# First attention of a four-layer model on one core: four sequences under way with two PSUM banks each, and the inverse sums applied to the values

**Trace summary.** How to read it: one execution, slowest core, us unless ns; L and a number is a source line. 1 busy time by engine, 2 the same in 40 slices (tenths; PEclk the granted TensorE clock), 3 DMA queues, 4 the chain that set the end, 5 groups by cost and what they waited for, 6 DMA issues and landing times. The chain is left out here.

```text
span 10754.1 us, 230083 instructions
## 1 busy us (share of the span) xinstructions
PE 8971.1 (83%) x100055; PEld 6474.4 (60%) x100055; DVE 8436.9 (78%) x11449; ACT 4719.5 (44%) x8947; POOL 3865.2 (36%) x1555
## 2 busy tenths in 40 slices
PE   5665687899999999999999488888888888879967
PEld 3443232366666666666666377777777777746525
DVE  4558767888778888877878499999999999877532
ACT  4431223355555555555555244444444444412232
POOL 0000000122222222222322188888888888700000
PEclk8775787899999999999999799999999999889977
DMA  0000000111111111111111000000000000134400
GB/s 10 1 3 0 4 0 0 34 25 27 37 27 39 25 27 38 25 39 26 27 28 24 18 1 1 1 1 1 1 1 1 1 1 1 22 81 95 84 4 10
DMA packets 160385, 213.15 MB, mean 20 GB/s; under 512 B 52283, under 2 KB 76745, under 8 KB 158540
## 3 DMA queue, kind: packets, MB, share of 16 engines
q1 hardware_dynamic: 159372, 198.42, 7.9%
HBM read 100.77 MB, written 3.15 MB: 10 GB/s over the span
## 5 line engine op out<-in xcount | busy, mean ns | idle before, releaser
L1634 POOL TENSOR_TENSOR E<-K,X 128x2048 f32<-128x2048 f32 (+9 forms) x768 | 2722.5, 3575 | 664.4 <-DVE EV L1667 345.6
L1323 POOL TENSOR_TENSOR B<-raw,rot 128x512 f32<-128x512 f32 x768 | 1138.6, 1505 | 2821.6 <-DVE raw L1361 2821.6
L1618 ACT ACTIVATE E<-E 128x512 f32<-128x512 f32 (+63 forms) x4096 | 1354.9, 407 | 1681.9 <-DVE E L1658 1681.9
L1557 PE MATMUL ps<-ident,E 128*128 128x128 f32 (+15 forms) x10240 | 1375.6, 290 | 449.7 <-ACT E L1618 448.3
L1557 PEld LDWEIGHTS ps<-ident,E 128*128 128x128 f32 (+15 forms) x10240 | 1182.0, 138 | 552.3 <-ACT E L1618 510.1
L1658 DVE TENSOR_TENSOR E<-E,ps 128x2048 f32<-128x2048 f32 (+9 forms) x768 | 1315.3, 1713 | 6.5 <-POOL E L1634 6.5
L1667 DVE TENSOR_TENSOR EV<-E,ps 128x2048 f32<-128x2048 f32 (+9 forms) x768 | 1305.6, 1700 | 0.0
L1557 PE MATMUL ps<-ident,EV 128*128 128x128 f32 (+15 forms) x10240 | 1293.4, 279 | 0.0
L1557 PEld LDWEIGHTS ps<-ident,EV 128*128 128x128 f32 (+15 forms) x10240 | 1149.2, 134 | 31.6
L108 PE MATMUL ps<-qkv,xsT 128*128 128x512 f32 (+1 forms) x3072 | 1115.7, 607 | 55.4 <-ACT kT L1287 42.0
L113 PE MATMUL ps<-ident,E 128*128 128x128 f32 x4352 | 635.6, 297 | 244.0 <-DVE E L424 196.9
(11 more groups left out here) (389 smaller groups left out, 14703.4 us busy)
## 6 DMA issues: line engine op xcount, KB each, us to landing
V<-V SPq DMA_DIRECT2D x1440, 64.0 KB, 2.3
spread<-l2f_rows SPq DMA_DIRECT2D x128, 512.0 KB, 8.8
qkv<-in_L_ffn_Wqkv SPq DMA_DIRECT2D x6, 1536.0 KB
wo<-in_L_ffn_Wo SPq DMA_DIRECT2D x6, 512.0 KB
rot<-in_rotary SPq DMA_DIRECT2D x24, 128.0 KB
wo<-in_L_attn_Wo SPq DMA_DIRECT2D x128, 4.0 KB
wd<-in_L_ffn_w_down SPq DMA_DIRECT2D x2, 1024.0 KB, 16.0
out<-x SPq DMA_DIRECT2D x1, 2048.0 KB
```

Of the source, the lines that this page charges most:

```text
L1323: i_ = e.tensor_tensor(sl["B"][:, j, :, o:o + 32], sl["raw"][:, j, :, i:i + 32], w["rot"][:, 2 + j, t, o:o + 32].unsqueeze(1).to_broadcast ...
L1557: i = c.pe.matmul(c.ps[0:r, sl["bank"] + bank, q:q + P], by_key(buf, nk, n)[:, k, q:q + r], c.ident[:, :], start=k0 + k == 0 and q == 0, s ...
L1618: i = e.activation(E[:, k, 0:seen(k0 + k)], E[:, k, 0:seen(k0 + k)], ACT.Exp)
L1634: e.tensor_tensor(E, keys.unsqueeze(2).to_broadcast(shape), bound.unsqueeze(1).to_broadcast(shape), ALU.subtract).then_inc(differences)
```

**Old kernel.**

- measured, median of 3: 10747.3 us (10740.16 to 10751.62)
- the profiled execution: 10755.3 us, span 10754.1 us
- busy over the span: PE 8971.1 us (83%), DVE 8436.9 (78%), ACT 4719.5 (44%)
- mean granted TensorE clock: 0.907
- the attention of the first layer: about 55 to 750 us of the span

**Task.**

```python
def _L0_attn_ref(x, Wq, Wk, Wv, Wo):        # 8 sequences of 512, 16 heads of 8 columns
    q, k, v = (proj(Wq), proj(Wk), proj(Wv))
    scores = jnp.einsum('bhqd,bhkd->bhqk', q, k) * scale + _sliding_mask(S)   # window of 128
    attn = jax.nn.softmax(scores, axis=-1)
    y = jnp.einsum('bhqk,bhkd->bhqd', attn, v)
    y = y.transpose(0, 2, 1, 3).reshape(B, S, D_MODEL)
    return jnp.einsum('bsd,ed->bse', y, Wo)
```

**Modification.** Four sequences are under way, with two banks each, and two, four and six entries of the list behind the first. A step handles four heads, so there are twice as many steps, and the projections of queries and keys are made in pieces of two banks. The exponentials are no longer scaled. The inverse sums are written out 32 wide per head (R), turned by one transpose more per step, copied by ScalarE to SBUF in two pieces (RT), and multiplied with the product of exponentials and values, on VectorE, on its way to SBUF. The copy of the transposed exponentials goes to ScalarE in even steps and to VectorE in odd ones, whole. The four heads of a step stand in two row groups for the scores and in two column groups for the values, in place of four. The values are kept without padding, and a matmul reads 32 columns from each head's first, of which the output projection's zero rows drop 24.

```diff
 def l0_attention(c, ins, x, xnT):
-    H, D, HG, QD = 16, 8, 8, 32
-    G = H // 4
+    H, D, HG, QD, SLOTS = 16, 8, 4, 32, 4
+    G = H // HG
     with ExitStack() as ctx:
         sb = lambda name, shape, dt=F32: c.sb(ctx, name, shape, dt)
-        w = sb("w", [P, 4, P])
         w_in = c.sem("l0a_w")
         padded = c.sem("l0a_padded")
+        mask = band_mask(c, ctx, "l0mask", 2 * P, P, P - 1)
+        wqk = sb("wqk", [P, 2, G, 4, QD])
+        slots = [dict(bank=2 * s, qk=sb("qk", [P, 2, G, SEQ]), v=sb("v", [P, TPS * P + QD]), yT=sb("yT", [P, G, SEQ]),
+                      E=sb("E", [P, HG, 2 * P]), PT=sb("PT", [P, HG, 2, P]), m=sb("m", [P, HG]), r=sb("r", [P, HG]),
+                      R=sb("R", [P, 2, 2, QD]), RT=sb("RT", [P, 2, P])) for s in range(SLOTS)]
+        w = slots[0]["yT"][:, :, 0:P]
+        wo = slots[1]["yT"][:, 0, :].rearrange("p (g h d) -> p g h d", g=G, d=QD)
         for j, n in enumerate(("Wq", "Wk", "Wv", "Wo")):
             c.sp.dma_start(w[:, j, :], ins["L0_attn_" + n]).then_inc(w_in, 16)
-        mask = band_mask(c, ctx, "l0mask", 2 * P, P, P - 1)
-        wqk, wo = sb("wqk", [P, 2, G, 4, QD]), sb("wo", [P, G, 4, QD])
-        slots = [dict(bank=4 * s, qk=sb("qk", [P, 2, G, SEQ]), v=sb("v", [P, TPS, H, QD]), yT=sb("yT", [P, G, SEQ]),
-                      E=sb("E", [P, HG, 2 * P]), PT=sb("PT", [P, HG * 2, P]), m=sb("m", [P, HG]), r=sb("r", [P, HG])) for s in range(2)]
...
-                e.memset(sl["v"][:, :, :, :], 0.0)
+                e.memset(sl["v"][:, TPS * P:], 0.0)
...
         def steps(s):
-            for b in range(s, NB, 2):
-                yield from ((n, (b, j)) for j in range(2) for n in ("qk_mm", "qk_ev"))
+            for b in range(s, NB, SLOTS):
+                yield from ((n, (b, j, u)) for j in range(2) for u in range(2) for n in ("qk_mm", "qk_ev"))
                 yield from (("v_mm", b), ("v_ev", b))
                 for t in range(TPS):
-                    for half in range(2):
-                        yield from ((n, (b, t, half)) for n in ("scores", "max", "exp", "norm", "turn", "copy", "sum", "y_ev"))
+                    for g in range(G):
+                        yield from ((n, (b, t, g)) for n in ("scores", "max", "exp", "turn", "copy", "sum", "y_ev"))
                 yield from (("out", b), ("add", b))
-        order = rounds([list(steps(s)) for s in range(2)], (0, 6))
+        order = rounds([list(steps(s)) for s in range(SLOTS)], (0, 2, 4, 6))
         nth = ordinals(order)
...
+        copies = {it: (copied_a, copied_d)[it[2] % 2] for n, it in order if n == "copy"}
+        nth_copy = ordinals([(("a", "d")[it[2] % 2], it) for n, it in order if n == "copy"])
+        nth_copied = lambda it: nth_copy[("a", "d")[it[2] % 2], it]
         def span(t):
             nk = 2 if t else 1
-            return nk, nk * P, 3 - nk
+            return nk, nk * P
+        def scores_of(bk, jj, u, kw):
+            return c.ps[:, bk + jj, (u + 1) * 2 * P - kw:(u + 1) * 2 * P]
+        def values(v, t, h):
+            return v[:, t * P + h * D:t * P + h * D + QD]
         def pe(e):
             for name, it in order:
                 b = it[0] if isinstance(it, tuple) else it
-                sl = slots[b % 2]
+                sl = slots[b % SLOTS]
...
                 elif name == "scores":
-                    _, t, half = it
-                    nk, kw, _ = span(t)
-                    S = c.ps[:, bk:bk + 4, :].rearrange("p a (h k) -> p (a h) k", k=2 * P)
-                    if (t, half) == (0, 0):
+                    _, t, g = it
+                    nk, kw = span(t)
+                    if (t, g) == (0, 0):
                         e.wait_ge(v_ev, nth["v_ev", b])
                     else:
-                        e.wait_ge(y_ev, nth["y_ev", (b, t - 1 + half, 1 - half)])
-                    for a in range(4):
+                        e.wait_ge(y_ev, nth["y_ev", (b, t, g - 1) if g else (b, t - 1, G - 1)])
+                    for a in range(2):
                         mm(c, c.ps[:, bk + a, :].rearrange("p (a k) -> p a k", a=2)[:, :, 2 * P - kw:], c.ident_bf[:, :],
                            mask[:, 2 * P - kw:].unsqueeze(1).to_broadcast([P, 2, kw]), True, False)
                     for u in range(2):
-                        for j in range(4):
-                            i = mm(c, S[:, 2 * j + u, 2 * P - kw:], qk[32 * j:32 * j + 32, 0, 2 * half + u, t * P:(t + 1) * P],
-                                   qk[32 * j:32 * j + 32, 1, 2 * half + u, (t + 1) * P - kw:(t + 1) * P], False, True)
+                        for jj in range(2):
+                            j, k = 2 * (g % 2) + jj, 2 * (g // 2) + u
+                            i = mm(c, scores_of(bk, jj, u, kw), qk[32 * j:32 * j + 32, 0, k, t * P:(t + 1) * P],
+                                   qk[32 * j:32 * j + 32, 1, k, (t + 1) * P - kw:(t + 1) * P], False, True)
                     i.then_inc(scored)
                 elif name == "turn":
-                    nk, kw, _ = span(it[1])
-                    e.wait_ge(normed, nth["norm", it])
-                    for hh in range(HG):
+                    nk, kw = span(it[1])
+                    e.wait_ge(exped, nth["exp", it])
+                    for h in range(HG):
                         for kb in range(2 - nk, 2):
-                            n = 2 * hh + kb
-                            i = tr(c, c.ps[:, bk + n // 4, (n % 4) * P:(n % 4 + 1) * P], E[:, hh, kb * P:(kb + 1) * P])
+                            i = tr(c, c.ps[:, bk + h // 2, (2 * (h % 2) + kb) * P:(2 * (h % 2) + kb + 1) * P], E[:, h, kb * P:(kb + 1) * P])
                     i.then_inc(turned)
                 elif name == "sum":
-                    _, t, half = it
-                    nk, kw, _ = span(t)
-                    e.wait_ge(copied_a, nth["copy", it])
-                    e.wait_ge(copied_d, nth["copy", it])
-                    for kb in range(2 - nk, 2):
-                        for u in range(2):
-                            for j in range(4):
-                                i = mm(c, c.ps[32 * j:32 * j + 32, bk + u, 0:P], v[:, t - 1 + kb, HG * half + 4 * u + j, :],
-                                       PT[:, 2 * (2 * j + u) + kb, :], kb == 2 - nk, kb == 1)
+                    _, t, g = it
+                    nk, kw = span(t)
+                    e.wait_ge(inverted, nth["turn", it])
+                    e.wait_ge(copies[it], nth_copied(it))
+                    tr(c, c.ps[:, bk + 1, 0:P], sl["R"][:, :, :, :].rearrange("p u j d -> p (u j d)")).then_inc(r_turned)
+                    for u in range(2):
+                        for kb in range(2 - nk, 2):
+                            for jj in range(2):
+                                j, k = 2 * (g % 2) + jj, 2 * (g // 2) + u
+                                i = mm(c, c.ps[32 * j:32 * j + 32, bk, u * P:(u + 1) * P], values(v, t - 1 + kb, 4 * k + j), PT[:, 2 * jj + u, kb, :],
+                                       kb == 2 - nk, kb == 1)
                     i.then_inc(summed)
...
+        def turned_of(bk, nk):
+            return c.ps[:, bk:bk + 2, :].rearrange("p a (h k q) -> p (a h) k q", h=2, k=2)[:, :, 2 - nk:, :]
         def act(e):
             for name, it in order:
                 b = it[0] if isinstance(it, tuple) else it
-                sl = slots[b % 2]
+                sl = slots[b % SLOTS]
...
                 elif name == "exp":
-                    nk, kw, _ = span(it[1])
-                    S = c.ps[:, bk:bk + 4, :].rearrange("p a (h k) -> p (a h) k", k=2 * P)
+                    nk, kw = span(it[1])
                     e.wait_ge(maxed, nth["max", it])
-                    for hh in range(HG):
-                        i = e.activation(E[:, hh, 2 * P - kw:], S[:, hh, 2 * P - kw:], ACT.Exp, scale=D ** -0.5, bias=m[:, hh:hh + 1],
-                                         accum_out=r[:, hh:hh + 1])
+                    for h in range(HG):
+                        i = e.activation(E[:, h, 2 * P - kw:], scores_of(bk, h // 2, h % 2, kw), ACT.Exp, scale=D ** -0.5, bias=m[:, h:h + 1],
+                                         accum_out=r[:, h:h + 1])
                     i.then_inc(exped)
-                elif name == "copy":
-                    nk, kw, step = span(it[1])
-                    pT = c.ps[:, bk:bk + 4, :].rearrange("p a (h k) -> p (a h) k", k=P)
+                elif name == "copy" and it[2] % 2 == 0:
+                    nk, kw = span(it[1])
                     e.wait_ge(turned, nth["turn", it])
-                    e.activation(PT[:, 2 - nk:8:step, :], pT[:, 2 - nk:8:step, :], ACT.Copy).then_inc(copied_a)
-                elif name == "y_ev":
-                    _, t, half = it
-                    e.wait_ge(summed, nth["sum", it])
-                    e.activation(sl["yT"][:, 2 * half:2 * half + 2, t * P:(t + 1) * P], c.ps[:, bk:bk + 2, 0:P], ACT.Copy).then_inc(y_ev)
+                    e.activation(PT[:, :, 2 - nk:, :], turned_of(bk, nk), ACT.Copy).then_inc(copied_a)
```

(89 more changed lines are left out.)

**Forecast.** The bound was to move from one step's chain to PE: about 551 us with added transposes and matmuls, 484 at clock 0.9, a 590 us stage at 82% busy, 105 less. Forecast 10,645 us, range 10,600 to 10,715.

**After the run.** Run time went down by 0.95%.

The changed kernel takes 10,642.96 us (median of 4, 10,642.5 to 10,647.64) against 10,748.28 us (median of 4); the ratio is 0.9905, with a 95% interval from 0.9894 to 0.9917. That is 105 us less, and the forecast was 10,645.

What follows compares the result with a forecast made beforehand.

Steps and rivals of the forecast that it cites:

- this chain: First layer's attention: the chain of one step bounds it, PE idle 6.8 us per round waiting for scaled exponentials.
- one round of sixteen heads: Attention before the change: all sixteen heads take 18.9 us from transposes to transposes.
- Taking the scaling out of the chain: Attention: the change removes scaling from the step's chain, its wide steps alone being 105 us of DVE.
- Fewer groups side by side: Attention scores and values on PE: two groups take half as much again as four, 125 us becoming 187.
- The transposes of the inverse sums: Attention on PE: 128 added transposes of R at 0.2 us each, 25 us.
- The clock: Attention on PE: granted clock rises from 0.79 to 0.9 when busier, turning 551 us into 484.
- The sum: Attention: PE's 484 us at 82% busy make a stage of 590 us, 105 less; other stages untouched.
- it doesn't grow: Attention: DVE's busy time, 362 us before the change, does not grow.
- The way to the other side: Attention: two groups don't overlap, PE gains 250 us, kernel takes about 10,790 us; slower by over 0.2% given 0.06.

**Why the prediction was right in its time, and where its steps were not.**

**The main cause: twice as many sequences under way fill TensorE's idle time.** The kernel went from 10,748.28 to 10,642.96 us, ratio 0.9905. In the kernel before, TensorE waited 197 us of the 695 us attention for scaled exponentials; in the changed one it waits 0.8 us for exponentials, and it is busy for 561 of 605 us. The run that shows the cause: with four sequences but the exponentials scaled as before, the kernel took 10,642.9 us, ratio 0.9899, the whole gain. With the changed steps but two sequences under way it took 10,868 us (one execution), and its attention ended 205 us later. The prediction named this chain and this cause. It put one round of sixteen heads at 18.9 us; the round took 19.8, since the row it read was cut off by the start of its window. The time forecast does not use that figure.

**Taking the scaling out of the chain.** The prediction counted it among the gains. With it alone, in the kernel before, the time was 10,707 us (ratio 0.9955): with two sequences this part is worth 46 us, its own extra work counted. With four it is worth nothing, 10,642.9 without it and 10,642.96 with it. Two things are seen there: the other sequences leave only 22 us of the wait for scaled exponentials, where it had been 197, and the transposes of the inverse sums cost TensorE 43 us. So most of the wait that this part removes is already gone, and its own work uses up what is left.

**Fewer groups side by side.** The prediction took half as much again for scores and values with two groups in place of four, 125 us becoming 187. The trace shows that their time doubled: 1.13 us for four heads where 1.15 us had been enough for eight, 1.07 for 1.08 with the values; 110.0 us for 55.0 in the wide scores, 25.8 for 12.1 in the narrow ones, and 131.7 for 68.7 with the values. This term was put at less than half of its size: it was +132 us, not +62. The granted clock was 1.00 at the places compared. With the values of a step spread over four column groups again, they took 84.0 us. So 48 of the 63 us that the values cost more came from fewer groups side by side; the other 15 are not explained. For the scores no such run was made. The Trainium skill, TensorE: Matmul & The Clock Gate, section Part 3, Packing small matmuls, lists a measured speedup of 3.07 for four row tiles. The traces here show the step from two groups to four, a factor of 2.0 for the scores (1.13 x 2 us for eight heads against 1.15).

**The transposes of the inverse sums.** Forecast at 0.2 us each, 25 us; the trace gives 0.33 us each in the records and 42.8 us busy.

**The clock.** Forecast to rise from 0.79 to 0.9; the rows give 0.95. TensorE went from busy 67% to busy 93% of the stage, and the transposes of the exponentials, the same in number, fell from 176.0 to 130.7 us busy. In the kernel before, the waits of 6.8 us seen around 300 us were followed by transposes at half clock: sixteen of them took 3.38 us right behind such a wait, and 1.97 soon after, at full clock:

```profile
338.65 3.38 PE L113 MATMUL ps<-ident,E 128*128 128x128 f32 x16 [6.82 <-DVE E L424]
342.30 1.97 PE L113 MATMUL ps<-ident,E 128*128 128x128 f32 x16 [0.27 <-DVE E L424]
```

So the filled idle time paid twice: these transposes alone took TensorE 45 us less, set against the 91 us by which the attention got shorter. The forecast also scaled the scores and values by the clock, though the rows it priced them from already stood at 1.00.

**The sum.** The forecast was 484 us of TensorE at 82% busy, 590 us of stage and 105 us less. It was 561 us at 93%, 605 us of stage and 91 less. One error, too little matmul work (77 us), was for the most part made up by another, too much idle time (106 us for 44). That the kernel's time was right to 2 us is luck on top: the other 22 us by which the two traces differ lie in layers whose code is the same. What is behind the attention took between 9,981 and 10,003 us in the traces of all these kernels, whose code there is one and the same, so that stretch varies by some 20 us without a change to it. Nothing here shows why.

**VectorE.** The prediction said that it doesn't grow. It grew from 362 to 396 us. The 132 us of scaling are gone, but an inversion 32 wide per head takes 0.95 us per step, 122 us in all, where 12.9 us had been enough, and the multiplication of the result 54 us.

**The way to the other side** was that two groups would not overlap at all, at three times the time and 10,790 us. The time doubled and stopped there. TensorE was busy for 97 us more in the stage, and its idle time fell from 231 to 44 us.

**What bounds the stage now** is not one engine, as far as the runs go. With four column groups for the values, 48 us of product less on TensorE, the kernel stayed at 10,644 us, though in the trace the stage was 18 us shorter; the wait for the result of the step before, on VectorE, grew from 27.6 to 44.0 us. That change relieved VectorE by 27 us and ScalarE by 38 too, so it doesn't test TensorE by itself. With 70 us of inversion taken from VectorE the kernel stayed at 10,648. With both it took 10,608 us, ratio 0.9864 (0.9847 to 0.988), the stage was 42 us shorter, and the wait was 27.1 us. The clock blurs these comparisons: by its mean, TensorE spent some 60 us of the changed kernel's stage at half clock and some 80 in the two kernels with four column groups, which by estimate costs them 10 us. A busy share of 93% on TensorE looked like a bound, and a relief of 48 us there gave the stage 18. VectorE itself stands 118 us waiting for exponentials at the head of its list; whether another order of that list would help was not tried.

**What to carry to other kernels.**

Here one engine idled for a third of a stage behind a chain through three engines, and more chains under way were worth more than a shorter chain. Don't add up the gains of both, since they remove the same wait. Price what the finer split costs in the same breath: halving the matmuls that stand side by side in small row or column groups doubled their time for the same work here. And when one engine seems full, read from the trace where the stage ends, and not the kernel's time alone, and cut a second engine's work together with its work before concluding that neither matters.

**What the runs showed of the hardware.**

The inversion on VectorE costs by the element, far more than a copy: 4 elements took 178 ns, 128 took 953, 256 took 1752, so 6.2 ns for each more ((1752 - 953) / 128), while a copy of the same 128 took 227 ns. To spread a few inverse values, invert first and then copy. The Trainium skill, VectorE: DVE Perf Modes, section Walkthrough: the 8-slice pipeline in each mode, says that the reciprocal is an iterative division with a repeat count of 8; a cost per element well above a copy's, 6.2 ns here, is in line with that, though no run here looks inside the instruction.

The granted clock of TensorE rose as its idle time was filled: 0.79 with TensorE busy 67% of the attention, 0.86 at 73% (two sequences, inverse sums on the values) and 0.95 at 93%. So a part of each gain from filling comes back as faster matmuls. But the busy share alone doesn't set it: it was 0.93 at 92% in one kernel and 0.99 at 93% in another. In the changed kernel the clock stood at half, 0.50, for 25 us in which TensorE was busy for 24; in the 10 us before, it had been busy for 8.3:

```profile
405.00:415.00 10.00, 8.26 (x73) 5.58 (x73) 8.65 (x17) 7.17 (x33) 0.00 (x0) 0.90 0.01 2
415.00:440.00 25.00, 24.35 (x130) 14.77 (x129) 14.14 (x26) 14.03 (x66) 0.00 (x0) 0.50 0.00 1
...
434.41 2.08 PE L108 MATMUL ps<-qk 32*128 32x256 f32 x8
```

The score matmuls of a step took 2.08 us there, and 1.13 at full clock. What set off this stretch is not shown.
